# Cross-attention in float32 parts: both parts of the queries made on VectorE, the exponentials of a unit in one run on ScalarE

**Profiler page.** How to read it: one execution, slowest core, us unless ns; L and a number is a source line. 1 busy time by engine, 2 the same in 40 slices (tenths; PEclk the granted TensorE clock), 3 DMA queues, 4 the chain that set the end, 5 groups by cost and what they waited for, 6 DMA issues and landing times.

```text
span 875.7 us, 25421 instructions
## 1 busy us (share of the span) xinstructions
PE 846.7 (97%) x9274; PEld 662.4 (76%) x9274; DVE 667.3 (76%) x1057; ACT 619.0 (71%) x2929; POOL 458.7 (52%) x412
## 2 busy tenths in 40 slices
PE   7999878999999999999999999999999999999997
PEld 6798656777777777777777777777777777777775
DVE  4575768878888888778878888887788788888862
ACT  5426767778777767776787777777767877776740
POOL 5303654655565566556555655665565556556430
PEclk9999978999999999999999999999999999999999
DMA  9793794777887788777877787777787778777675
GB/s 322 256 323 85 166 233 108 194 198 190 204 219 195 193 197 204 202 182 193 208 207 190 206 205 207 182 193 197 203 207 185 203 188 207 178 204 170 161 190 176
DMA packets 83667, 173.74 MB, mean 198 GB/s; under 512 B 17272, under 2 KB 25688, under 8 KB 83288
## 3 DMA queue, kind: packets, MB, share of 16 engines
q1 hardware_dynamic: 83544, 172.14, 75.3%
HBM read 62.63 MB, written 24.90 MB: 100 GB/s over the span
## 4 chain that ended last, share of the span: by engine, by line
PE 86%; ACT 5%; DVE 4%; DMA 3%; SPq 2%; issue 1%; ACTq 0%; DVEq 0%
PE s_bank L502 13%; PE q_bank L476 11%; PE q_bank L477 10%; PE q_bank L478 10%; PE o_bank L534 9%; PE o_bank L535 9%; PE o_bank L536 9%; PE pv_bank L518 9%; ACT probs L671 4%; SPq L333 2%; DMA by_key<-blocks 1%; DVE top L811 1%; DMA x_raw<-xT 1%; DVE wo_lo L800 1%; DVE wq_lo L777 1%
## 5 line engine op out<-in xcount | busy, mean ns | idle before, releaser
L671 ACT ACTIVATE probs<-s_bank,top 128x120 f32<-128x120 f32 x1280 | 445.8, 402 | 178.0 <-DVE ip_s L813 178.0
L671 ACT ACTIVATION_READ_ACCUMULATOR probs<-s_bank,top 128x1 f32 x1280 | 317.4, 248 | 0.0
L906 POOL TENSOR_TENSOR probs<-probs,shares 128x960 f32<-128x960 f32 x160 | 285.3, 1805 | 0.0
L912 POOL TENSOR_TENSOR x_lo<-x_raw,x_hi 128x512 fp32r<-128x512 f32 x75 | 95.8, 1286 | 261.4 <-ACT x_hi L658 261.4
L837 DVE STREAM_TRANSPOSE blocks<-probs 128x1024 f32<-128x1024 f32 x160 | 197.6, 1235 | 7.2 <-POOL probs L906 7.0
L811 DVE TENSOR_REDUCE top<-s_bank 128x8 f32<-128x960 f32 x160 | 184.2, 1151 | 9.8 <-PE s_bank L502 3.0
L476 PE MATMUL q_bank<-x_lo,wq_hi 128*128 128x512 f32 x400 | 169.2, 423 | 0.0
L477 PE MATMUL q_bank<-x_hi,wq_lo 128*128 128x512 f32 x400 | 160.5, 401 | 0.0
L478 PE MATMUL q_bank<-x_hi,wq_hi 128*128 128x512 f32 x400 | 160.1, 400 | 0.0
L502 PEld LDWEIGHTS s_bank<-keys,q_hi 32*128 32x128 f32 x2560 | 107.3, 188 | 40.8 <-issue 40.8
L502 PE MATMUL s_bank<-keys,q_hi 32*128 32x128 f32 x2560 | 126.5, 278 | 7.9 <-ACT probs L671 7.9
(11 more groups left out here) (118 smaller groups left out, 1255.2 us busy)
## 6 DMA issues: line engine op xcount, KB each, us to landing
by_key<-blocks SPq DMA_DIRECT2D x640, 128.0 KB, 2.5
x_raw<-xT SPq DMA_DIRECT2D x76, 256.0 KB, 3.3
residual<-xT SPq DMA_DIRECT2D x75, 256.0 KB, 3.6
outT<-out_sb SPq DMA_DIRECT2D x75, 256.0 KB, 3.4
raw<-wk SPq DMA_DIRECT2D x8, 320.0 KB, 4.8
raw<-wv SPq DMA_DIRECT2D x8, 320.0 KB, 6.4
raw<-wkip SPq DMA_DIRECT2D x8, 320.0 KB, 3.5
raw<-wvip SPq DMA_DIRECT2D x8, 320.0 KB, 8.4
```

The costliest lines, as they stand in the source:

```text
L671: last = nc.scalar.activation(probs[:, u % 2, j, rt, 0:TEXT], s_bank[:, j, at:at + TEXT], ACT.Exp, bias=top[:, u % 2, j, rt:rt + 1], accum ...
L906: nc.gpsimd.tensor_tensor(part, part, shares[:, slot, 0, 8 * half:8 * half + 8].unsqueeze(2).to_broadcast([P, 8, TEXT]), ALU.mult).then_in ...
L912: nc.gpsimd.tensor_tensor(x_lo[:, c % XRING, :], x_raw[:, c % 2, :], x_hi[:, c % XRING, :].bitcast(F32), ALU.subtract).then_inc(x_lo_done, 1)
```

**Starting point.**

| what | number |
|---|---|
| time, median of 3 runs | 881.4 us (878.78 to 881.92) |
| profiled execution | 878.04 us, span 875.7 us |
| TensorE matmul (PE) | 846.7 us, 97% of the span |
| TensorE weight load (PEld) | 662.4 us, 76% |
| VectorE (DVE) | 667.3 us, 76% |
| ScalarE (ACT) | 619.0 us, 71% |
| GpSimd (POOL) | 458.7 us, 52% |
| shares of the chain that ended last | PE 86%, ACT 5%, DVE 4%, DMA 3% |

**Reference program.**

```python
q = _split_heads(hidden_states @ w_q, HEADS)
out_text = _merge_heads(_sdpa(q, k, v))                    # 120 text keys
out_ip = _merge_heads(_sdpa(q, k_ip, v_ip, mask=mask_ip))  # 8 image keys
out = out_text + IP_SCALE * out_ip
out = out @ w_out + b_out
out = out + residual
```

**Modification.** VectorE takes over the copy of the queries' high part and goes on to the low part without another engine between. ScalarE runs the exponentials of four heads one after the other. The copy keeps its two waits: for the projection, and for the scores of the unit before, which read the old high part. VectorE's split stands where the subtraction stood, between the two transposes of unit i-2.

```diff
-            def q_high(u):
-                act.wait_ge(q_mm, u + 1)
-                wait(act, score_mm, u)
-                nc.scalar.activation(q_hi[:, :], q_bank[:, :], ACT.Copy).then_inc(q_hi_done, 1)
...
             for i in range(LAST):
                 s = i - SCORED
                 if is_unit(s):
-                    exps(s, 0)
-                    exps(s, 1)
-                if is_unit(i):
-                    q_high(i)
-                if is_unit(s):
-                    exps(s, 2)
-                    exps(s, 3)
+                    for j in range(J):
+                        exps(s, j)
                     ip_exps(s)
...
-            def q_low(u):
+            def split_q(u):
+                dve.wait_ge(q_mm, u + 1)
+                wait(dve, score_mm, u)
+                nc.vector.tensor_copy(q_hi[:, :], q_bank[:, :]).then_inc(q_hi_done, 1)
                 dve.wait_ge(q_hi_done, u + 1)
                 nc.vector.tensor_tensor(q_lo[:, :], q_bank[:, :], q_hi[:, :].bitcast(F32), ALU.subtract).then_inc(q_lo_done, 1)
...
                 if is_unit(r):
                     turn(r, 0)
                 if is_unit(i):
-                    q_low(i)
+                    split_q(i)
                 if is_unit(r):
                     turn(r, 1)
```

**Effect.** The kernel needs nearly the same time, 0.4% less.

The changed kernel takes 875.48 us (median of 20 runs, 874.08 to 879.87) against 879.25 us for the kernel before in the same comparison (median of 20 runs, 877.41 to 882.38). The ratio is 0.996, with a 95% interval of 0.9949 to 0.997: a gain of about 3.5 us, 2.6 to 4.5 us by the interval.

The account below looks back on a forecast made before the run. TensorE was taken to bound the kernel where the change acts; a start-up gain of 2.0 us, up to 2.9 us, off the 881.4 us median gave 879.0 us, with a range of 875.8 to 882.8 us.

Parts of the forecast that it names:

- the start-up: Before 160 us: the chain passes through ScalarE's query copy; removing it gains 2.0 us, up to 2.9 us.
- the steady state would give nothing: From 400 to 800 us: TensorE is busy for all 400.00 us, so moving work from ScalarE to VectorE cannot shorten it.
- VectorE's 56.5 us of waiting for ScalarE: Over 80 units: VectorE's wait for ScalarE's copy, 0.71 us each, goes away, so its order in a unit hardly moves.
- VectorE could take the copy: Each unit: VectorE gains a 128x512 copy of 0.6 to 0.69 us, busy near 349 of 400 us, still under TensorE.
- The feared way to a slower kernel: Some 70 steady units: longer VectorE block makes TensorE wait about 0.15 us each, about 890 us; slower by over 0.5%: 0.09.
- The base: Whole kernel before the change: a median of 881.4 us, from which the forecast gain was taken.
- the sum by places: Start-up: 0.49 us from each query copy at 82.72, 101.59, 136.98 and 148.59 us, 2.0 us together.
- at most 2.9 us: Start-up: the gain if all six of TensorE's waits for the exponentials, 7.9 us together, shorten by 0.49 us.

**Why the prediction was right on the start-up and wrong on the number.**

**The main cause.** The time came out of the start-up, from ScalarE's copy of the queries standing among the exponentials of the first units (a unit is 512 tokens and four heads, one step of the pipeline). The first two steps took 9.16 us each with the copy and 8.69 us without it. With a useless copy of the same size put back in every step, and nothing else undone, they took 9.16 us again, and the kernel 879.22 us against 880.73 us for the kernel before (ratio 0.9987, 0.997 to 1.0005): about 1.1 us of the gain of 3.5 us was left, by the interval none to 2.6 us. With the wait for the projection put back but no copy, it took 876.86 us (ratio 0.995, 0.9931 to 0.997), and the gain stayed. With the change in the first eight units alone it took 878.6 us against 880.73 us (ratio 0.9969, 0.995 to 0.9989). Three such copies in the first seven steps alone made it 887.7 us, 0.9% slower than the kernel before. An estimate from the profiles: they lengthened units 0 to 9 from 91.59 to 101.34 us, 0.46 us for each of 21 copies, so that seven copies, one a step, come to 3.2 us, near the gain.

**That the steady state would give nothing: right.** The prediction said that nothing moved between VectorE and ScalarE can shorten a stretch in which TensorE is busy for 400.00 of 400 us. From unit 9 to unit 79 the two kernels differ by 0.02 us in 674.5. The stretch does scatter, over the eight kernels profiled: in three it took 675.32, 675.63 and 676.56 us, and there TensorE's matmuls waited 0.9, 1.3 and 2.1 us for transfers of transposed exponentials. In the five where these waits were 0.4 us or less it took 674.56 us with the copy on ScalarE, and 674.33 to 674.66 us with it on VectorE. With the change from unit 8 on alone the kernel took 880.94 us against 880.73 us (ratio 0.9989, 0.9972 to 1.0007). VectorE's 56.5 us of waiting for ScalarE was long, but in these units TensorE's matmuls did not wait for it: from 165 to 835 us of the kernel before they waited only for one transfer of transposed exponentials, 0.4 us.

**That VectorE could take the copy: right.** The copy was put at 0.6 to 0.69 us on VectorE, and the trace has 0.654 us (minimum, median and maximum in ns):

```profile
L834 DVE CAST q_hi<-q_bank x80: 650/654/692, 63.2 to 829.8; 128x512 fp32r<-128x512 f32 x80
```

VectorE was forecast to be busy near 349 us of the 400 from 400 to 800 us, and was at 346.4. The Trainium skill, "VectorE: DVE Perf Modes", section on the TRN2 errata, gives a PSUM-to-SBUF operation of N elements 120 + N cycles at 0.96 GHz where no perf mode divides N; an estimate from that page for 512 elements, with N undivided, is 658 ns. The trace agrees, with 654 ns. The feared way to a slower kernel, steady units late by 0.15 us each, or some 10 us in all, did not come.

**The base: wrong.** The prediction took its 2.4 us off a median of three runs, 881.4 us. Over 20 runs the kernel before is at 879.25 us, and its profiled execution of 878.04 us stood below all three. Of the 3.5 us by which the 879.0 us missed 875.48 us, 2.15 us are this step: with the base of 20 runs the same sum would have given 876.9 us. The range ended at 875.8 us, 0.3 us too high.

**The size of the gain: 1.4 us too small, and the sum by places was not what happened.** Forecast were four places of 0.49 us in the chain of the start-up where ScalarE's copy stands, 2.0 us, at most 2.9 us, and 2.4 us was taken; the medians differ by 3.77 us, with 2.6 to 4.5 us by the interval of the ratio. The forecast read the chain only from 80 us on and so left out the copy at 73 us, among the exponentials of the first unit. It also left out one at 111.80 us, but there VectorE's copy, 0.70 us, took its place in the chain of the kernel after. The two in the chain of the kernel before:

```profile
73.56 0.49 ACT q_hi L663
...
111.80 0.61 ACT q_hi L663
```

By VectorE's first read of the scores, unit by unit, the profile has:

| interval | before, us | after, us | difference |
|---|---|---|---|
| units 0 to 3 | 28.02 | 27.10 | -0.92 |
| unit 3 to 4 | 9.78 | 9.92 | +0.14 |
| unit 4 to 5 | 9.70 | 9.13 | -0.57 |
| unit 5 to 6 | 15.93 | 14.44 | -1.49 |
| unit 6 to 7 | 11.61 | 11.12 | -0.49 |
| unit 7 to 8 | 9.24 | 10.24 | +1.00 |
| unit 8 to 9 | 9.76 | 9.64 | -0.12 |

They add up to 2.45 us, which is what the forecast took, but partly by luck. The first row is two copies, 0.47 us each; from unit 2 to 3 nothing was gained (9.70 and 9.72 us). Three of the others are not copies of 0.49 us.

From unit 5 to 6 ScalarE had stood 1.06 us for the projection in the middle of the exponentials; without the stop it was through at 122.6 us, not at 125.7. But in both kernels it then waited for the next load of x, 0.69 us before and 0.89 us after, and that load landed 2.85 us earlier. Its piece of the chain, kernel before and then kernel after:

```profile
119.30 7.04 DMA x_raw<-xT
```

```profile
120.15 3.34 DMA x_raw<-xT
```

The load took 6.86 us with the change in the first eight units alone, and 3.37 us with the stop put back but no copy, so the early landing is not shown to come from the change.

From unit 3 to 4 and from 7 to 8 TensorE ran, in the changed kernel, in part at the lower of its two clocks. Its scores of unit 4 started 1.42 us earlier in the changed kernel but took 1.26 us longer; the chain, before and then after:

```profile
104.97 1.56 PE s_bank L502 x48
```

```profile
103.55 2.82 PE s_bank L502 x42
```

The windows of the kernel after:

```profile
105.00:110.00 5.00, 5.00 (x37) 4.11 (x34) 4.24 (x7) 2.38 (x14) 5.00 (x5) 0.50 0.81 173
...
140.00:145.00 5.00, 5.00 (x14) 3.86 (x14) 4.97 (x8) 2.60 (x15) 4.38 (x3) 0.54 0.81 185
145.00:150.00 5.00, 5.00 (x57) 3.54 (x59) 3.72 (x7) 3.80 (x21) 1.21 (x1) 1.00 0.18 39
```

and of the kernel before:

```profile
105.00:110.00 5.00, 5.00 (x58) 4.23 (x59) 4.01 (x8) 3.05 (x13) 4.38 (x4) 0.72 0.73 157
...
145.00:150.00 5.00, 5.00 (x24) 4.06 (x23) 4.22 (x8) 4.26 (x24) 2.71 (x3) 1.00 0.62 143
```

From 105 to 107 us, where the scores of both kernels ended, the granted clock was 0.50 of full speed in the changed kernel and 1.00 before; the 0.72 above is a mean with what came after. With the change in the first eight units alone the clock was 1.00 from 105 to 110 us, and unit 3 to 4 took 9.29 us: 0.49 us less than the 9.78 us before, as forecast for this place. The projection for unit 8 likewise fell into a stretch at 0.54, with 0.43 us a matmul against 0.23 us right behind it, and there TensorE itself, not ScalarE, set the time. The +1.00 us of that row is not shown to come from the change either: where ScalarE still had a copy in that interval, it took 9.24 us before, but 10.26 us with the useless copy in every step and 10.67 us with the change in the first eight units alone.

**What stays open.** How much of the 3.5 us is the copy and how much the stop for the projection: units 0 to 9 took 1.08 us more with the stop alone than in the changed kernel, in one profile each, while the times show no loss, and kernels without a copy differ by up to 2.9 us there. Whether a copy in each steady step is free: with a useless copy from step 8 on, units 9 to 79 took 674.66 us against 674.54 us by the trace, but the time was 878.43 us against 879.73 us for the kernel before (ratio 0.9985, 0.9959 to 1.0011), which holds the whole gain and none. And where the 1.3 us lie by which the medians differ more than the two profiles do up to unit 9: 0.33 us stand behind unit 79, the rest in no stretch of these profiles.

**What to carry to other kernels.**

A pipelined kernel has a filling phase with another limit than its steady state: here TensorE lacked the output projection for eight steps, and a 0.49 us copy on ScalarE, hidden for 70 units, set the time of the first few. Look there for what an off-path engine still costs, and count its copies from the first unit on. And when the forecast gain is a few tenths of a per cent, take the base from as many runs as there are, the profiled one among them; the three here spread over 3.1 us, for a gain of 3.5 us.

**What the runs showed of the hardware.**

A ScalarE copy of 128x512 out of PSUM among other activations has a record of 637 ns but moves what follows by 0.49 us in the chain; three in a row, each waiting for the one before, took 0.50, 0.61 and 0.60 us. The Trainium skill, "ScalarE: Activation LUTs", section on what ACT_TABLE_LOAD costs, says that activations back to back overlap by about 93 ns, and gives one with immediate scale and bias 186 ns + 0.833 ns per element; the estimate from that page for 512 elements is 612 ns and 519 ns net. The trace, with 637 ns and 0.49 us, is near both.

The time to VectorE's first read of the scores of unit 0, ahead of every copy that these kernels move or add among the exponentials, lay between 68.38 and 71.25 us over the eight profiles. That spread of 2.9 us is nearly as large as the effect studied, and it is why the comparison above goes by intervals between units and not by points of the span. Seventy steady units scatter less, from 674.33 to 676.56 us, and the longest stretches are those in which TensorE waited longest for the transfers of transposed exponentials: 2.1 us in the longest, none in the changed kernel's 674.54 us.
